# Last cross attention: two ScalarE copies moved ahead of passes, and the turn of threshold rows moved up by three row scores

## The chip, the cores and the metric

One core of a Trainium2 chip runs the whole kernel. The time is in device microseconds (us); the time before is 2366.09 us, the median of three runs (2362.43 to 2367.87).

## What is computed

The reference is a perceiver-like network of four layers, each a cross attention, a self attention and a feed-forward part, over x of 256 rows by 256 features and a context of 4096 rows. The change touches the cross attention of the last layer (L3) alone:

```python
Q = _split_heads(x @ Wq.T + bq, N_HEADS)                      # 16 heads of 16 features, 256 queries
K = _split_heads(knowledge_embeddings @ Wk.T + bk, N_HEADS)   # 4096 keys
V = _split_heads(knowledge_embeddings @ Wv.T + bv, N_HEADS)
scores = jnp.einsum('bhsd,bhnd->bhsn', Q, K) / SCALE
topk_scores, topk_indices = jax.lax.top_k(scores, 32)
sparse_weights = jax.nn.softmax(topk_scores, axis=-1)
...
context = jnp.einsum('bhsk,bhskd->bhsd', sparse_weights, sel_V)
```

Each query attends to its 32 best keys of 4096, head by head.

## The kernel before

The block of `largest` (L2153 on) does not gather anything. For each head it finds the 32nd and 33rd largest score of each query, takes a threshold half way between them, and adds the negative threshold to the scores as three more rows of the product. A score below its threshold is then negative, and its weight is made to vanish before values are mixed with weights.

**Two passes over the scores.** The *row pass* puts queries on partitions: `score(n, c)` (L2238) makes one bank of 128 queries by 512 keys. There are 32 rows n (16 heads by 2 tiles of queries) of 8 cuts c each. VectorE takes the 8 largest of each 128-wide set (`candidate`, L2423, four to a cut) and then, in `find` (L2436, L2438), the 33 largest of the candidates: nine finds for row n - 1, laid between the candidates of row n, two to a cut from cut 0 to cut 3 and one in cut 4. The *column pass* puts keys on partitions. It goes in sub-passes j of 512 keys by 256 queries, 8 to a head, 128 in all. For each one:

- `shift(j)` (TensorE, four matmuls, L2252) makes scores minus threshold in the pair of banks j % 2. It waits for the exp of sub-pass j - 2, which frees the pair, and in the first of a head for `place` of that head.
- `ease(j)` (ScalarE, L2337) takes Relu(-1e20 x) into `r`. In every fourth sub-pass (3 and 7 of a head) it is a plain copy (L2333), and GpSimd's `pick` (L2397, L2399) does the masking instead.
- `push(j)` (TensorE, L2252 again and L2277) makes the shifted scores again and subtracts `r`, so that scores below the threshold go to minus infinity. Sub-passes 3 and 7 have none.
- `exp(j)` (ScalarE, L2346) writes the weights.
- `mix(j)` (TensorE, L2292) adds values times weights into bank 7; sub-passes 3 and 7 wait for `pick`.

In the last head, from sub-pass 120 (`DIRECT`) on, there is no ease and no push; VectorE's `choose` (L2444) does the masking.

**Per head.** `thresholds(h)` on GpSimd (L2384 to L2390, seven small operations) makes the threshold of 128 x 2 queries in three bf16 parts, once the finds of both rows are done; it stands in GpSimd's order at sub-pass 4 of head h - 1, behind the pick of sub-pass 3. `turn(h)` on TensorE (two transposes, L2246) brings the parts to rows, in one place of the ring of score banks. `place(h)` on ScalarE (L2350) copies the rows into the stacked queries. `put(h)` on ScalarE (L2354) copies the finished mix of a head out of bank 7; mix(0) of the next head waits for it, since it writes the same bank.

**The ring.** Row scores and turns share banks 4 to 6. `place_of(i)` numbers score i in the ring and leaves out the places that `turn_at(h)` gives to turns. `free_ring` (L2221 on) makes TensorE wait until the user three places back has been read: VectorE's candidates for a score, ScalarE's place for a turn.

**The order of the work is written out by hand.** TensorE runs a loop over `at`, each with a pair of sub-passes x, x + 1 (x = 2 (at - 7)), the mixes of x - 4 and x - 3, and four row scores:

```python
shift(x); score(n, c); shift(x + 1); mix(x - 4); mix(x - 3)
score(n, c + 1); push(x); score(n, c + 2); push(x + 1); score(n, c + 3)
```

The turn of head h comes at the end of the `at` that has sub-passes 6 and 7 of head h - 1. ScalarE runs over the same pairs: both eases, then both exps; `put` of the head before between eases and exps at sub-pass 4, and `place` of the next head behind both exps at sub-pass 6. SP loads the stacked keys of a head into one of four buffers once the exps of the head four back are done.

Of the kernel before, what the change touches and what calls it, by code (L numbers as in the profile page):

```python
# [32 lines left out]
NH = 16  # L33
# [2119 lines left out]
def largest(core, oT, qs, qd, kd, values, scale):  # L2153
# [19 lines left out]
    PER = ST // 4  # L2173
    SUBS = NH * PER
    DIRECT = SUBS - PER
    LAG = 7
# [11 lines left out]
    halves = lambda ap: ap.rearrange("p (a b) -> p a b", b=BANK)  # L2188


    turn_at = lambda h: 4 * (4 * h + LAG) + h
    place_of = lambda i: i + max(0, i // 4 - LAG + 4) // 4
    ring = lambda at: core.bank[4 + at % 3]
    turned_in = lambda h: ring(turn_at(h)).bitcast(BF16)[0:ROWS_M, 0:T]
    with core.scratch() as flags:
        missed, again, total = flags("missed", [P, NT]), flags("again", [P, 1], mybir.dt.int32), flags("total", [P, 1])
        adder = flags("adder", [P, 32])
        with core.scratch() as sb:
# [13 lines left out]
            with core.block() as block:  # L2212
# [8 lines left out]
                def _(pe):  # L2221
                    def free_ring(at):

                        if at < 0:
                            return
                        turns = sum(turn_at(h) < at for h in range(NH))
                        if any(turn_at(h) == at for h in range(NH)):
                            pe.wait_ge(*placed.reached(turns + 1))
                        else:
                            pe.wait_ge(*topped.reached(min(NT * CUT, at - turns + 1)))  # L2230

                    def score(n, c):
                        h, t = divmod(n, TT)
                        i = n * CUT + c
                        if t == 0 and c == 0:
                            pe.wait_ge(*stack_in[h % KEYS].reached(16 * STACK_DMAS * (h // KEYS + 1)))
                        free_ring(place_of(i) - 3)
                        nc.tensor.matmul(ring(place_of(i)), qs[0:STACK, h, t * P:(t + 1) * P],  # L2238
                                         ks[0:STACK, h % KEYS, c * BANK:(c + 1) * BANK], start=True, stop=True).then_inc(*scored.step())

                    def turn(h):

                        pe.wait_ge(*split.reached(h + 1))
                        free_ring(turn_at(h) - 3)
                        for t in range(TT):
                            last = nc.tensor.transpose(turned_in(h)[:, t * P:(t + 1) * P], m3[:, h % 2, t, :], core.ident16[:])  # L2246
                        last.then_inc(*turned.step())
# [9 lines left out]
                    def shift(j):  # L2257

                        h, i = divmod(j, PER)
                        if i == 0:  # L2260
                            pe.wait_ge(*placed.reached(h + 1))
                        if j == 0:
                            pe.wait_ge(*ones_in.reached(1))
                        if j >= 2:
                            pe.wait_ge(*weighed.reached(j - 1))
                        if j - 2 >= DIRECT:
                            pe.wait_ge(*chosen.reached(j - 1 - DIRECT))
                        keys_by_queries(j, lambda k: True, True).then_inc(*shifted.step())

                    def push(j):  # L2270

                        if j == 0:
                            pe.wait_ge(*negated.reached(1))
                        pe.wait_ge(*eased.reached(j + 1))
                        keys_by_queries(j, lambda k: k % 2 == 0, False)
                        for k in range(2):
                            last = nc.tensor.matmul(pair(j)[:, k, :], minus[:], r[:, j % 2, k * BANK:(k + 1) * BANK],  # L2277
                                                    start=False, stop=True)
                        last.then_inc(*pushed.step())

                    def mix(j):
                        h, i = divmod(j, PER)
                        if by_pool(j):
                            pe.wait_ge(*picked.reached(picks(j) + 1))
                        elif by_push(j):
                            pe.wait_ge(*weighed.reached(j + 1))
                        else:
                            pe.wait_ge(*chosen.reached(j + 1 - DIRECT))
                        if i == 0 and h >= 1:
                            pe.wait_ge(*out_.reached(h))  # L2290
                        for k in range(4):
                            last = nc.tensor.matmul(core.bank[7][32 * k:32 * k + 32, 0:T], vp[:, 4 * i + k, h * VW:h * VW + 32],  # L2292
                                                    pT[:, j % HELD, k * T:(k + 1) * T], start=i == 0, stop=i == PER - 1)
                        last.then_inc(*mixed.step())
# [4 lines left out]
                    for at in range(SUBS // 2 + LAG + 2):  # L2299
                        n, c = at // 2, 4 * (at % 2)  # L2300
                        x = 2 * (at - LAG)
                        if 0 <= x < SUBS:
                            shift(x)
                        if n < NT:
                            score(n, c)
                        if 0 <= x < SUBS:
                            shift(x + 1)
                        if 4 <= x < SUBS + 4:
                            mix(x - 4)
                            mix(x - 3)  # L2310
                        if n < NT:
                            score(n, c + 1)
                        if 0 <= x < SUBS and by_push(x):
                            push(x)
                        if n < NT:
                            score(n, c + 2)
                        if 0 <= x < SUBS and by_push(x + 1):
                            push(x + 1)
                        if n < NT:
                            score(n, c + 3)  # L2320
                        h, behind = divmod(at - LAG + 1, 4)
                        if behind == 0 and 0 <= h < NH:
                            turn(h)

                @block.scalar
                def _(act):
                    def ease(j):

                        act.wait_ge(*shifted.reached(j + 1))
                        if by_pool(j):  # L2330
                            if picks(j) >= 2:
                                act.wait_ge(*picked.reached(picks(j) - 1))
                            nc.scalar.copy(halves(y[:, picks(j) % 2, :]), pair(j)).then_inc(*eased.step())  # L2333
                        else:
                            if pushes(j) >= 2:
                                act.wait_ge(*pushed.reached(pushes(j - 1)))
                            nc.scalar.activation(halves(r[:, j % 2, :]), pair(j), ACT.Relu, scale=-STEEP).then_inc(*eased.step())  # L2337

                    def exp(j):
                        if by_push(j):  # L2340
                            act.wait_ge(*pushed.reached(pushes(j) + 1))
                        else:
                            act.wait_ge(*shifted.reached(j + 1))
                        if j >= HELD:
                            act.wait_ge(*mixed.reached(j - HELD + 1))
                        nc.scalar.activation(halves(pT[:, j % HELD, :]), pair(j), ACT.Exp, scale=scale).then_inc(*weighed.step())  # L2346

                    def place(h):
                        act.wait_ge(*turned.reached(h + 1))
                        nc.scalar.copy(qs[STACK:STACK + ROWS_M, h, :], turned_in(h)).then_inc(*placed.step())  # L2350

                    def put(h):
                        act.wait_ge(*mixed.reached((h + 1) * PER))
                        nc.scalar.copy(strips[:, h * T:(h + 1) * T], core.bank[7][:, 0:T]).then_inc(*out_.step())  # L2354

                    stack_queries(act, qs, qd, queries_in)
                    for v in range(values.early, ST):
                        values.keep(act, v, banks=(0, 1))
                    place(0)
                    for x in range(0, SUBS, 2):  # L2360
                        h, i = divmod(x, PER)
                        for j in (x, x + 1):
                            if j < DIRECT:
                                ease(j)
                        if i == 4 and h >= 1:
                            put(h - 1)
                        for j in (x, x + 1):
                            exp(j)
                        if i == PER - 2 and h + 1 < NH:
                            place(h + 1)  # L2370
                    put(NH - 1)

                @block.gpsimd
# [386 lines left out]
```

## Time and profile before

| | |
|---|---|
| median of 3 runs | 2366.09 us |
| the profiled execution's own time | 2366.64 us |
| its span | 2364.9 us |
| mean granted TensorE clock | 0.86 |
| TensorE matmul busy | 76% |
| VectorE busy | 57% |
| ScalarE busy | 44% |
| GpSimd busy | 16% |

Times in rows are microseconds from the start of the span. PE is TensorE (PEld its weight loads), DVE VectorE, ACT ScalarE, POOL GpSimd, SP SyncE; L2346 is line 2346 of the kernel. PEclk is the granted TensorE clock as a share of 2.4 GHz. A row of the timeline gives start, duration, engine, line, operation, out<-in with shapes, the count of instructions merged into it, and in brackets how long the engine sat idle before it and what ended that. "psum" is any bank. The block that the change touches lies between about 1690 and 2109 us; three of the four cross attentions use other code.

### The profile page before, as it was taken

The page shows a single profiled execution, that of the slowest core. Times are in us where ns is not written, and L with a number is a line of the kernel's source. Part 1 is how long each engine was busy: PE and PEld are TensorE (multiplying, and loading weights), DVE is VectorE, ACT ScalarE, POOL GpSimd, SP SyncE. Part 2 cuts the span into 40 slices and gives each one's busy share as a digit, 9 for nine tenths or more (in the row PEclk, how much of TensorE's full clock was granted, in tenths as well). Part 3 has the DMA queues.
Part 4 walks back from the last instruction along what each step waited for, and adds up shares of the span by engine and source line. Part 5 has one row for each costly group of instructions (what it writes and reads, how often), then busy time and mean ns, then how long its engine had stood idle before and what let it go on. Part 6 is the DMA issues. An engine that isn't in the chain of part 4 may idle for free. (4 is left out here: it accounts for less than half of the span.)

```text
span 2364.9 us, 31899 instructions
## 1 busy us (share of the span) xinstructions
PE 1796.8 (76%) x11528; PEld 1051.6 (44%) x11528; DVE 1353.4 (57%) x3366; ACT 1042.7 (44%) x1595; POOL 388.7 (16%) x245
## 2 busy tenths in 40 slices
PE   4558998947479995399968999458778888865499
PEld 3433443536234444288633443225434444433388
DVE  4948881649388823322348881233698888846500
ACT  1435666515356661011335666112246666642232
POOL 2670000003610000000050000000234444420000
PEclk9879998769699995599989998678879999986799
DMA  4172310011643101423272310522601112000332
GB/s 120 58 150 53 55 28 19 1 34 34 150 77 55 28 1 46 158 94 141 63 160 56 55 28 1 218 80 69 139 14 35 34 28 41 15 2 2 107 102 81
DMA packets 97454, 155.52 MB, mean 66 GB/s; under 512 B 19573, under 2 KB 80840, under 8 KB 90763
## 3 DMA queue, kind: packets, MB, share of 16 engines
q1 hardware_dynamic: 96523, 150.28, 24.6%
q10 hardware_dynamic: 768, 3.15, 0.9%
q8 instruction: 93, 1.52, 0.3%
q14 instruction: 70, 0.57, 0.1%
HBM read 126.39 MB, written 27.00 MB: 65 GB/s over the span
## 5 line engine op out<-in xcount | busy, mean ns | idle before, releaser
L1507 PE MATMUL psum<-area,ctxT 128*128 128x256 f32 x512 | 148.3, 429 | 41.1 <-PEq L97 40.1
L2252 PE MATMUL psum<-I-16503qs,I-16508ks 99*128 99x256 bf16 x872 | 142.7, 290 | 46.8 <-ACT I-16503qs L2350 25.2
L2346 ACT ACTIVATE I-16521pT<-psum 128x1024 f32<-128x1024 f32 x128 | 127.5, 1023 | 110.0 <-PE psum L2277 104.1
L1682 ACT ACTIVATE I-11860pT<-psum 128x1024 f32<-128x1024 f32 x128 | 131.1, 1024 | 63.7 <-PE psum L1626 62.0
L1682 ACT ACTIVATE I-6308pT<-psum 128x1024 f32<-128x1024 f32 x128 | 131.1, 1024 | 63.0 <-PE psum L1626 61.3
L1682 ACT ACTIVATE I-1118pT<-psum 128x1024 f32<-128x1024 f32 x128 | 131.1, 1024 | 62.8 <-PE psum L1626 61.1
L1507 PEld LDWEIGHTS psum<-area,ctxT 128*128 128x128 f32 x512 | 110.6, 219 | 78.6 <-issue 57.5
L2423 DVE MAX8 I-16509cand<-psum 128x8 f32<-128x128 f32 x512 | 119.0, 285 | 32.7 <-PE psum L2238 31.7
L1710 DVE TENSOR_REDUCE I-11861pm<-psum 128x1 f32<-128x512 f32 x192 | 122.3, 686 | 24.7 <-PE psum L1603 24.7
L1710 DVE TENSOR_REDUCE I-6309pm<-psum 128x1 f32<-128x512 f32 x192 | 122.3, 686 | 23.7 <-PE psum L1603 23.7
L1710 DVE TENSOR_REDUCE I-1119pm<-psum 128x1 f32<-128x512 f32 x192 | 122.3, 686 | 23.4 <-PE psum L1603 23.4
L2423 DVE MAX8 ctxT<-psum 128x8 f32<-128x128 f32 x512 | 117.2, 286 | 28.7 <-PE psum L2238 28.1
L2252 PEld LDWEIGHTS psum<-I-16503qs,I-16508ks 99*128 99x128 bf16 x872 | 81.4, 103 | 116.9 <-ACT I-16521pT L2346 54.2
L2238 PE MATMUL psum<-I-16508ks,I-16503qs 96*128 96x512 bf16 x256 | 104.4, 427 | 20.5 <-DVE ctxT L2423 11.0
L2397 POOL TENSOR_SCALAR I-16520y<-I-16520y 128x1024 f32<-128x1024 f32 x30 | 83.2, 2772 | 174.0 <-ACT I-16520y L2333 174.0
L2292 PE MATMUL psum<-I-16521pT,I-16026vp 128*32 128x256 f32 x1024 | 78.7, 430 | 22.1 <-ACT ctxT L2354 22.1
L2337 ACT ACTIVATE I-16519r<-psum 128x1024 bf16<-128x1024 f32 x90 | 88.9, 1025 | 11.2 <-PE psum L2252 11.2
L1639 PE MATMUL psum<-I-11860pT,I-11431vp 128*32 128x256 f32 x1024 | 82.6, 393 | 0.7 <-ACT I-11860pT L1682 0.5
L1519 POOL MEMSET I-11431vp<- 128x512 f32 (+1 forms) x2 | 1.4, 770 | 496.9 <-POOLq L97 496.9
L1639 PE MATMUL psum<-I-6308pT,I-5503vp 128*32 128x256 f32 x1024 | 82.4, 393 | 0.7 <-ACT I-6308pT L1682 0.5
L1639 PE MATMUL psum<-I-1118pT,I-190vp 128*32 128x256 f32 x1024 | 82.2, 392 | 0.7 <-ACT I-1118pT L1682 0.5
L1626 PE MATMUL psum<-I-11858qs,I-11859ks 99*128 99x256 bf16 x512 | 79.5, 278 | 1.8 <-DVE I-11858qs L1727 1.8
(661 smaller groups left out, 3710.6 us busy)
## 6 DMA issues: line engine op xcount, KB each, us to landing
I-15059up_w<-in_L_ffn_w SPq DMA_DIRECT2D x8, 1024.0 KB, 11.6
I-15060down_w<-in_L_ffn_w SPq DMA_DIRECT2D x8, 1024.0 KB, 11.3
I-29189up_w<-in_L_ffn_w SPq DMA_DIRECT2D x8, 1024.0 KB, 5.0
I-29190down_w<-in_L_ffn_w SPq DMA_DIRECT2D x8, 1024.0 KB, 7.6
I-10323up_w<-in_L_ffn_w1T SPq DMA_DIRECT2D x8, 896.0 KB, 4.6
I-10324gated_w<-in_L_ffn_w3T SPq DMA_DIRECT2D x8, 896.0 KB, 7.0
I-10325down_w<-in_L_ffn_w2T SPq DMA_DIRECT2D x8, 896.0 KB, 9.5
key_parts<-I-256part SPq DMA_DIRECT2D x48, 128.0 KB
```

The source lines that it names most:

```text
L1507: last = nc.tensor.matmul(bank[:, 0:D], self.core.ctxT[:, k, i * P:(i + 1) * P], self.w[:, k, :], start=k == 0, stop=k == DT - 1)
L1626: last = nc.tensor.matmul(core.bank[2 * (i % 2) + h // 2][:, (h % 2) * T:(h % 2 + 1) * T], ks[:, head % RING, k * P:(k + 1) * P], qs[:, he ...
L1639: last = nc.tensor.matmul(core.bank[7][32 * h:32 * h + 32, 0:T], values.vp[:, k, at:at + 32], pT[:, i % 2, h * T:(h + 1) * T], start=k == ...
L1682: nc.scalar.activation(pT[:, i % 2, :].rearrange("p (a b) -> p a b", b=BANK), core.psum[:, 2 * (i % 2):2 * (i % 2) + 2, :], ACT.Exp, scale ...
L1710: nc.vector.tensor_reduce(pm[:, h * TT + t, c:c + 1], core.bank[4 + i % 3], AX.X, ALU.max).then_inc(*top.step())
L2238: nc.tensor.matmul(ring(place_of(i)), qs[0:STACK, h, t * P:(t + 1) * P], ks[0:STACK, h % KEYS, c * BANK:(c + 1) * BANK], start=True, stop= ...
L2252: last = nc.tensor.matmul(pair(j)[:, k // 2, (k % 2) * T:(k % 2 + 1) * T], ks[:, h % KEYS, (4 * i + k) * P:(4 * i + k + 1) * P], qs[:, h, ...
L2292: last = nc.tensor.matmul(core.bank[7][32 * k:32 * k + 32, 0:T], vp[:, 4 * i + k, h * VW:h * VW + 32], pT[:, j % HELD, k * T:(k + 1) * T], ...
L2337: nc.scalar.activation(halves(r[:, j % 2, :]), pair(j), ACT.Relu, scale=-STEEP).then_inc(*eased.step())
L2346: nc.scalar.activation(halves(pT[:, j % HELD, :]), pair(j), ACT.Exp, scale=scale).then_inc(*weighed.step())
L2397: chain(nc.gpsimd.tensor_scalar(above, above, 0.0, None, ALU.is_ge))
L2423: last = nc.vector.max(cand(n)[:, 8 * j:8 * j + 8], sets[:, a, :, :])
```

## The change

In the ring, the turn of head h takes the place three scores earlier: behind the first of the four row scores of its `at` instead of behind the fourth. TensorE's order follows: score, turn, shift(x + 1). On ScalarE, `put` of the head before goes ahead of the two eases of sub-passes 4 and 5, and `place` of the next head goes ahead of the two exps of sub-passes 6 and 7. No instruction is added, removed or resized.

```diff
-    turn_at = lambda h: 4 * (4 * h + LAG) + h
-    place_of = lambda i: i + max(0, i // 4 - LAG + 4) // 4
+    turn_at = lambda h: 4 * (4 * h + LAG) - 3 + h
+    place_of = lambda i: i + (i + 3 + 16 - 4 * LAG) // 16 if i + 3 >= 4 * LAG else i
...
                         if n < NT:
                             score(n, c)
+                        h, behind = divmod(at - LAG + 1, 4)
+                        if behind == 0 and 0 <= h < NH:
+                            turn(h)
                         if 0 <= x < SUBS:
                             shift(x + 1)
...
                         if n < NT:
                             score(n, c + 3)
-                        h, behind = divmod(at - LAG + 1, 4)
-                        if behind == 0 and 0 <= h < NH:
-                            turn(h)
...
                         h, i = divmod(x, PER)
+                        if i == 4 and h >= 1:
+                            put(h - 1)
                         for j in (x, x + 1):
                             if j < DIRECT:
                                 ease(j)
-                        if i == 4 and h >= 1:
-                            put(h - 1)
+                        if i == PER - 2 and h + 1 < NH:
+                            place(h + 1)
                         for j in (x, x + 1):
                             exp(j)
-                        if i == PER - 2 and h + 1 < NH:
-                            place(h + 1)
                     put(NH - 1)
```

## Rows read from the trace of the kernel before

**Rows 1.** Windows; busy us (x instructions) by engine, then clock, DMA share, GB/s.
```profile
core 0: us, PE busy (x) PEld busy (x) DVE busy (x) ACT busy (x) POOL busy (x), PEclk, DMA share, GB/s
1800.00:1900.00 100.00, 81.61 (x634) 40.74 (x633) 82.56 (x375) 66.88 (x75) 47.33 (x45) 0.93 0.17 33
1892.00:1895.00 3.00, 3.00 (x19) 1.11 (x12) 0.89 (x4) 0.00 (x0) 1.19 (x6) 0.50 0.00 0
```

**Rows 2.** Waits, 1734 to 2108 us: who waited for whom, total, times, longest.
```profile
ACT I-16521pT L2346 <- PE psum L2277: 104.1, 65, 4.1
...
PE psum L2252 <- ACT I-16503qs L2350: 25.2, 16, 2.2
...
PE psum L2292 <- ACT ctxT L2354: 22.1, 14, 1.6
```

**Rows 3.** Timeline of ScalarE, one head from 1882 to 1906 us.
```profile
1882.07 2.11 ACT L2346 ACTIVATE I-16521pT<-psum 128x1024 f32<-128x1024 f32 x2 [0.92 <-PE psum L2277]
...
1887.08 1.94 ACT L2346 ACTIVATE I-16521pT<-psum 128x1024 f32<-128x1024 f32 x2 [1.08 <-PE psum L2277]
...
1890.71 0.40 ACT L2354 COPY ctxT<-psum 128x256 f32<-128x256 f32 x1
1895.19 2.11 ACT L2346 ACTIVATE I-16521pT<-psum 128x1024 f32<-128x1024 f32 x2 [4.08 <-PE psum L2277]
...
1900.20 1.94 ACT L2346 ACTIVATE I-16521pT<-psum 128x1024 f32<-128x1024 f32 x2 [1.08 <-PE psum L2277]
1902.17 0.36 ACT L2350 COPY I-16503qs<-psum 3x256 bf16<-3x256 bf16 x1
...
1906.08 2.11 ACT L2346 ACTIVATE I-16521pT<-psum 128x1024 f32<-128x1024 f32 x2 [0.92 <-PE psum L2277]
```

**Rows 4.** Timeline of the same head, TensorE and GpSimd.
```profile
1884.78 1.07 PE L2292 MATMUL psum<-I-16521pT,I-16026vp 128*32 128x256 f32 x16
...
1888.16 0.61 PE L2252 MATMUL psum<-I-16503qs,I-16508ks 99*128 99x256 bf16 x4 [0.68 <-ACT I-16521pT L2346]
...
1891.26 1.66 PE L2292 MATMUL psum<-I-16521pT,I-16026vp 128*32 128x256 f32 x16 [1.57 <-ACT ctxT L2354]
...
1893.36 0.20 POOL L2390 TENSOR_TENSOR I-16517m<-I-16516rest,I-16517m 128x2 bf16<-128x2 f32 x1
...
1896.74 0.38 PE L2238 MATMUL psum<-I-16508ks,I-16503qs 96*128 96x512 bf16 x1
...
1897.36 0.61 PE L2252 MATMUL psum<-I-16503qs,I-16508ks 99*128 99x256 bf16 x4 [0.24 <-ACT I-16521pT L2346]
```

**Rows 5.** Timeline of ScalarE in head 0, to exp(0) of head 1.
```profile
1744.69 1.94 ACT L2346 ACTIVATE I-16521pT<-psum 128x1024 f32<-128x1024 f32 x2 [0.23 <-PE psum L2277]
...
1749.52 2.12 ACT L2346 ACTIVATE I-16521pT<-psum 128x1024 f32<-128x1024 f32 x2 [1.06 <-PE psum L2277]
...
1754.54 1.94 ACT L2346 ACTIVATE I-16521pT<-psum 128x1024 f32<-128x1024 f32 x2 [1.08 <-PE psum L2277]
...
1762.02 2.13 ACT L2346 ACTIVATE I-16521pT<-psum 128x1024 f32<-128x1024 f32 x2 [2.52 <-PE psum L2277]
```

**Rows 6.** Timeline of VectorE ahead of the sub-passes: first find of two rows in succession.
```profile
1722.19 0.42 DVE L2436 MAX8 I-16511top<-ctxT 128x8 f32<-128x256 f32 x1
...
1731.72 0.43 DVE L2436 MAX8 I-16511top<-ctxT 128x8 f32<-128x256 f32 x1
```

**Rows 7.** Timeline of ScalarE in head 14: exp(0), exp(4), exp(6), and exp(0) of head 15.
```profile
2073.74 2.12 ACT L2346 ACTIVATE I-16521pT<-psum 128x1024 f32<-128x1024 f32 x2 [0.91 <-PE psum L2277]
...
2086.42 1.94 ACT L2346 ACTIVATE I-16521pT<-psum 128x1024 f32<-128x1024 f32 x2 [3.85 <-PE psum L2277]
...
2091.03 1.94 ACT L2346 ACTIVATE I-16521pT<-psum 128x1024 f32<-128x1024 f32 x2 [0.86 <-PE psum L2277]
...
2094.49 1.94 ACT L2346 ACTIVATE I-16521pT<-psum 128x1024 f32<-128x1024 f32 x2 [1.13 <-PE psum L2252]
```

**Rows 8.** Timeline of TensorE at the first turn.
```profile
1732.60 0.61 PE L2238 MATMUL psum<-I-16508ks,I-16503qs 96*128 96x512 bf16 x1 [0.51 <-DVE ctxT L2423]
1734.20 0.37 PE L2246 MATMUL psum<-ident,I-16517m 128*3 128x128 bf16 x2 [0.99 <-DVE ctxT L2423]
```

## The prediction

> **What bounds the kernel now.** The change touches one block of work, from about 1690 to 2109 us, so I read that stretch alone. First the windows [rows 1]: between 1800 and 1900 us no engine is full, VectorE and TensorE both stand at 82%, ScalarE at 67%, and the granted clock is 0.93. Such a picture means a chain that hops between engines. The 3 us window shows what the 0.93 is made of: full clock nearly everywhere and 1.2 GHz (0.50) in one piece of each head. Next the waits [rows 2]: ScalarE waits 104 us for pushes (L2277), TensorE 25 us for the copy of the threshold rows (16 times) and 22 us for the copy of the finished mix (14 times, 1.58 us each). Last, the timeline of one head on ScalarE [rows 3]. I name exp(j) by sub-pass j = 0 to 7 in the head; a row "x2" is exp(j), exp(j+1). exp(0) begins at 1882.07, exp(2) at 1887.08, exp(4) at 1895.19, exp(6) at 1900.20, the next exp(0) at 1906.08: steps of 5.01, 8.11, 5.01 and 5.88, together 24.01 us a head. Two of the steps are long, and each holds one of the moved copies.
>
> **Part 1, the copy of the finished mix (put).** Before, ScalarE does ease(4), ease(5), put, exp(4), exp(5). ease(5) needs shift(5), and on TensorE mix(0), which is the first of the new head and overwrites the strip bank, follows shift(5) at once and waits for put. So TensorE stands until put (1890.71) has ended, and the mix runs at 1891.26 [rows 4], 1.57 us late. Everything up to exp(4) hangs behind it: the score, push(4). From here on TensorE also runs at half clock: 16 mix matmuls take 1.66 us against 1.07 at 1884.78. After, put stands behind exp(3) and ahead of ease(4). Its own wait is for mix(7) of the head before, which TensorE ran at 1884.78 to 1885.85, so it starts when exp(3) has ended, some 1.94 us after exp(2), and has ended 0.40 later, at +2.35. mix(0) is wanted about 2.6 after exp(2) (shift(4) at +1.08, shift(5) some 0.9 later, 0.6 long). The bank is free by then. What the copy costs where it now stands: ease(4) and ease(5) move by 0.4, to end at about +4.1; push(4) wants ease(4) at +3.8, exp(4) comes at +4.8. Covered twice over, by TensorE's mix and by ScalarE's own idle time. How long is the step without the put? Head 0 has none, and shows it: exp(2) 1744.69 to exp(4) 1749.52, 4.83 us, at full clock [rows 5]. Saving 8.11 - 4.83 = 3.28 a head, of which 1.57 is the wait and 1.71 the clock.
>
> **Part 2, the threshold rows (turn and place).** Before, ScalarE does exp(6), exp(7), place, and TensorE's shift(0) of the next head waits for place: it can't start before 0.41 after place's 1902.17 (the copy takes 0.36), whereas an ordinary shift goes 1.08 after the start of the exp that frees its pair of banks (1888.16 against 1887.08) [rows 3, 4]. After, place stands ahead of exp(6), in the 1.08 us that ScalarE waits for push(6) anyway, and costs 0.36 of it. shift(0) then waits for exp(6) alone. That step is the same sequence as exp(2) to exp(4), a pair whose second member goes through GpSimd in front, so I take 4.83 for 5.88: 1.05 a head.
>
> For that the turn (two transposes, 0.27 us at full clock) has to be early too. It now stands on TensorE behind the first row score of its quarter and ahead of shift(7). That score runs 1.55 after exp(4) (1896.74), so the turn is due at +1.76; shift(7) waits for exp(5) until +2.17 (1897.36) in any case. In the gap the turn fits: cost 0, bounds 0 and 0.27 a head. Queued behind it on TensorE are shift(7), mixes 2 and 3, push(6). It waits for two things. GpSimd's split ends at 1893.56, 11.49 after exp(0) [rows 4]; the turn is due 5.01 + 4.83 + 1.76 = 11.60 after it. Slack 0.1, plus the 0.3 before shift(7): the thinnest place of the change. And VectorE must have read the score three ring places back, which it does by about 11.45 in the working below. The renumbered ring also holds a score back by one place while the turn is in it; the last score of that quarter waits for place, which is over by exp(6).
>
> The shift of the ring is only a renumbering; SP's loads of stacked keys hang on exp(7) of an earlier head and are not touched; GpSimd's order is not touched.
>
> **What is late next.** The head becomes 5.01 + 4.83 + 5.01 + 4.83 = 19.68 us. VectorE is the rival bound. Before the sub-passes begin it works without a pause, and one row of scores, 8 cuts with the finds of the row before, takes 1722.19 to 1731.72, 9.53 us, two rows a head 19.06 [rows 6]. That is below 19.68, 97% full. But its load is lumpy: the four cuts with finds cost 1.51 each, the four without 0.8. I walked it against the scores as TensorE issues them (at 1.55, 3.71, 4.81, 5.03, 6.54, 8.56, 9.65 and 10.74 after exp(0), from the same offsets as before) and VectorE falls back 1.5 us in the heavy cuts and catches up in the light ones. Each score finds its ring place free with 0.7 to 0.9 us to spare. So I take 19.68.
>
> **The sum.** Heads 1 to 13 run from exp(0) at 1762.02 to 2073.74 [rows 5, 7], 311.7 us; 13 x 19.68 = 255.8, saving 55.9. The end of head 0 (1754.54 to 1762.02, 7.48) becomes 4.83: 2.65. In head 14 exp(4) comes after 3.85 idle, where the next pair has 0.86 [rows 7]: 3.0. Its last pair to exp(0) of head 15, 3.46, becomes 1.95 (ScalarE free again): 1.5. At the start the first turn moves from 1734.20 to well ahead of the score of 1732.60 [rows 8]; shift(0), 0.8 behind the turn now, would follow that score at once, some 0.5 behind it. That is 1.9 us at TensorE; I take 1.7 at exp(0), since VectorE's ring holds the next scores (bounds 0 and 1.9). Sum 64.8 us. The stage's end starts the next stage, nothing else runs there, so all of it reaches the end. From the profiled execution's 2366.6 us (span 2364.9 and 1.7 around it; 0.5 above the median of the runs shown) that gives **2302 us**.
>
> **The rivals.**
> 1. *The clock still falls once a head.* For it: the fall is there now in every head, and the 1.57 wait is only part of what goes before it. The Trainium skill, "TensorE: Matmul & The Clock Gate", section "A second HAM failure mode: psum-queue depth-cycling", says that a kernel that cycles through PSUM banks can idle in small bits often enough for the clock to swing, with no long gap at all; this loop is of that kind, and by that rule the slow stretch would stay. Against it: head 0 has the same small gaps and no put, and shows the full-clock 4.83; and the 1.61 us stall at place passes without a fall in this head. Price, from the rows: 1.71 x 14 = 24 us, so 2326. Chance 0.15.
> 2. *GpSimd's split or VectorE sets the pace.* If the turn is late by a few tenths beyond its slack, or a score finds its ring place taken, each head costs some 0.3 to 0.9 more: 4 to 13 us, 2306 to 2315. For it: slack of 0.1 and VectorE 97% full. Against: neither chain of times is changed up to that point. Chance 0.14.
> 3. *Slower or nothing: place now waits ahead of two exps.* Before, a late turn held only the next head's shift; split had 7 us of slack. Now it holds shift(7), ScalarE's exp(6) and exp(7), and all mixes. Place: the turn at L2244's wait for split. Each us of lateness costs one a head; it decides from 64.8 / 14 = 4.6 us, where the gain is gone, and at 6 us late the kernel would be 20 us slower, 2386. It needs split to come later than now by that much; its inputs, the finds and the pick of sub-pass 3, sit in the part of the head that keeps its timing. Chance 0.03 for about no change, 0.03 for slower.
> 4. *Only one of the two parts works.* Put alone would leave about 17 us on the table (2319), inside the range. Chance 0.03.
>
> **How the numbers follow.** Forecast 0.62: its own range is 2292 (VectorE's 19.06 a head as floor, 14 x 0.62 = 9 us lower) to 2306 (the turn at 0.27 a head). With rivals 1, 2 and 4 the range reaches to 2326 and leaves out only the last cases. A change of 0.2%, 4.7 us, is what a measurement of this kernel can tell from none. Faster by more: 0.62 + 0.15 + 0.14 + 0.03 = 0.94; within 0.03; slower 0.03.
>
> **What would show it.** Right: exp(2) to exp(4) 4.8 and exp(6) to exp(0) 4.8, no wait of L2292 for L2354, no wait of L2252 for L2350 beyond the first, granted clock close to 1 in 1800 to 1900, VectorE above 95% busy, this stage 65 us shorter, and the stages ahead and behind unchanged. Part 2 wrong: L2246 or its weight load with idle time before it, and ScalarE's place waiting for it. Rival 1: windows of 0.50 in each head with no wait ahead of them. Rival 2: scores (L2238) waiting for VectorE's MAX8, and ScalarE's wait for pushes longer than 1.1 us. The prediction is wrong if the head takes over 21 us.

## The result, and the profile after

The changed kernel takes 2304.43 us, the median of 4 runs (2301.87 to 2305.75), against 2365.78 us before (4 runs). The ratio is 0.9742, with a 95% interval of 0.9726 to 0.9758: 61 us, or 2.6%, less. The forecast was 2302 us with a range of 2292 to 2326. The profiled execution took 2304.3 us, its span is 2302.5 us, 62.4 less than before.

First the timeline of ScalarE for one head, as in [rows 3]. The first row is exp(6) of the head before.

```profile
1869.73 1.94 ACT L2346 ACTIVATE I-16521pT<-psum 128x1024 f32<-128x1024 f32 x2 [0.69 <-PE psum L2277]
...
1874.57 2.11 ACT L2346 ACTIVATE I-16521pT<-psum 128x1024 f32<-128x1024 f32 x2 [1.06 <-PE psum L2277]
...
1879.58 1.94 ACT L2346 ACTIVATE I-16521pT<-psum 128x1024 f32<-128x1024 f32 x2 [1.08 <-PE psum L2277]
1881.40 0.38 ACT L2354 COPY ctxT<-psum 128x256 f32<-128x256 f32 x1
...
1884.41 2.11 ACT L2346 ACTIVATE I-16521pT<-psum 128x1024 f32<-128x1024 f32 x2 [0.79 <-PE psum L2277]
...
1888.37 0.36 ACT L2350 COPY I-16503qs<-psum 3x256 bf16<-3x256 bf16 x1
1889.42 1.94 ACT L2346 ACTIVATE I-16521pT<-psum 128x1024 f32<-128x1024 f32 x2 [0.69 <-PE psum L2277]
```

exp(0) 1874.57, exp(2) 1879.58, exp(4) 1884.41, exp(6) 1889.42: steps of 5.01, 4.83, 5.01, and 4.84 from exp(6) 1869.73 to exp(0). The head is 19.69 us instead of 24.01. Both copies now stand inside idle time that ScalarE had anyway: the wait in front of exp(4) is 0.79 and the one in front of exp(6) 0.69, where other pairs have 1.08.

The same stretch on TensorE and GpSimd, as in [rows 4]: the first mixes of the new head, GpSimd's last step of the split, the first score of the last quarter, the turn and shift(7).

```profile
1882.11 1.07 PE L2292 MATMUL psum<-I-16521pT,I-16026vp 128*32 128x256 f32 x16
...
1885.85 0.20 POOL L2390 TENSOR_TENSOR I-16517m<-I-16516rest,I-16517m 128x2 bf16<-128x2 f32 x1
1885.96 0.38 PE L2238 MATMUL psum<-I-16508ks,I-16503qs 96*128 96x512 bf16 x1
1886.27 0.27 PE L2246 MATMUL psum<-ident,I-16517m 128*3 128x128 bf16 x2
...
1886.58 0.61 PE L2252 MATMUL psum<-I-16503qs,I-16508ks 99*128 99x256 bf16 x4
```

The mix has no wait for put and runs at full clock. The split ends at 1886.05, the turn runs at 1886.27, 1.86 after exp(4), and shift(7) goes 2.17 after exp(4), as before. So the split is in time for the turn, and the turn holds nothing up.

The waits from 1730 to 2050 us, against [rows 2] (who waited for whom: total, times, longest), and the window of [rows 1]:

```profile
ACT I-16521pT L2346 <- PE psum L2277: 53.8, 59, 2.1
...
PEld psum L2246 <- POOL I-16517m L2390: 4.9, 14, 0.8
```

```profile
1800.00:1900.00 100.00, 89.96 (x748) 45.45 (x755) 97.79 (x458) 80.29 (x91) 59.84 (x56) 1.00 0.20 41
```

ScalarE's wait for pushes has halved, and no wait of L2292 for L2354 or of a matmul of L2252 for L2350 is left in the list. The second row is idle time of the turn's weight load, 0.32 us in an ordinary head; the point on part 2 below shows that it isn't lost to the split. The granted clock is 1.00 and VectorE is 97.8% busy.

Where did the 62.4 us of the span come from? The block itself, from the memset that opens it (1687.82 before, 1686.00 after) to the first copy behind it (2109.14 before, 2043.89 after), is 63.4 us shorter. The work ahead of it, which no edit touched, took 1.8 less, and the work behind it 2.9 more. That last piece can be seen at once in the next attention; TensorE before and after:

```profile
2169.40 1.97 PE L254 MATMUL psum<-area,I-27987yT 128*128 128x256 f32 x8 [3.08 <-PEq L97]
2172.08 1.53 PE L338 MATMUL psum<-I-27989k,I-27988q 128*128 128x256 f32 x6 [0.71 <-PEq L97]
```

```profile
2103.96 2.90 PE L254 MATMUL psum<-area,I-27987yT 128*128 128x256 f32 x8 [3.68 <-PEq L97]
2107.57 3.75 PE L338 MATMUL psum<-I-27989k,I-27988q 128*128 128x256 f32 x8 [0.71 <-PEq L97]
```

The same eight matmuls take 1.97 us in one execution and 2.90 in the other; the mean granted clock over 13 us around them is 1.00 before and 0.74 after. Traces of kernels that are equal up to the block differ in just this way: it opened anywhere from 1683.0 to 1690.6 us. The stretch behind the block, whose code is also the same, took 255.3 to 260.1 us. I read the experiments below by the length of a head, from exp(0) to the next exp(0), for that reason; among the heads of one kernel that keep the full clock it mostly agrees to 0.01 us.

### The profile page after: what moved, and what is told of

Its sections match the earlier page's. It is cut to its first block and busy times, and to the rows that moved or that the text cites. A ratio compares the mean times of both kernels' runs of the same rounds, so it can differ in the third digit from the quotient of the medians.

```text
span 2302.5 us, 31869 instructions
## 1 busy us (share of the span) xinstructions
PE 1771.4 (77%) x11498; PEld 1042.2 (45%) x11528; DVE 1344.4 (58%) x3366; ACT 1040.3 (45%) x1595; POOL 389.2 (17%) x245
## 3 DMA queue, kind: packets, MB, share of 16 engines
q1 hardware_dynamic: 96523, 150.28, 25.2%
## 5 line engine op out<-in xcount | busy, mean ns | idle before, releaser
L1682 ACT ACTIVATE I-1118pT<-psum 128x1024 f32<-128x1024 f32 x128 | 131.0, 1023 | 63.4 <-PE psum L1626 61.7
L2252 PE MATMUL psum<-I-16503qs,I-16508ks 99*128 99x256 bf16 x872 | 133.7, 276 | 32.2 <-ACT I-16521pT L2346 27.0
L2252 PEld LDWEIGHTS psum<-I-16503qs,I-16508ks 99*128 99x128 bf16 x872 | 75.9, 98 | 100.0 <-ACT I-16521pT L2346 55.6
L2423 DVE MAX8 I-16509cand<-psum 128x8 f32<-128x128 f32 x512 | 113.7, 280 | 3.5 <-PE psum L2238 3.5
L2238 PE MATMUL psum<-I-16508ks,I-16503qs 96*128 96x512 bf16 x256 | 99.6, 409 | 18.8 <-DVE ctxT L2423 11.2
L1626 PE MATMUL psum<-I-1116qs,I-1117ks 99*128 99x256 bf16 x512 | 79.2, 278 | 1.8 <-DVE I-1116qs L1727 1.8
```

The lines of the kernel that those rows point to most:

```text
L1626: last = nc.tensor.matmul(core.bank[2 * (i % 2) + h // 2][:, (h % 2) * T:(h % 2 + 1) * T], ks[:, head % RING, k * P:(k + 1) * P], qs[:, he ...
L1682: nc.scalar.activation(pT[:, i % 2, :].rearrange("p (a b) -> p a b", b=BANK), core.psum[:, 2 * (i % 2):2 * (i % 2) + 2, :], ACT.Exp, scale ...
L2252: last = nc.tensor.matmul(pair(j)[:, k // 2, (k % 2) * T:(k % 2 + 1) * T], ks[:, h % KEYS, (4 * i + k) * P:(4 * i + k + 1) * P], qs[:, h, ...
L2423: last = nc.vector.max(cand(n)[:, 8 * j:8 * j + 8], sets[:, a, :, :])
```

## The experiments

The theory is that of the prediction: each copy took its own wait away; the chain of exp, shift, mix, score, push sets the head at 19.69; VectorE stands just behind it; the turn fits in with almost no slack. The rivals are the clock as a thing of its own, and VectorE as the bound. A kernel given without a ratio ran once.

### Each part alone

The first kernel moves put only.

```diff
+                        if i == 4 and h >= 1:
+                            put(h - 1)
                         for j in (x, x + 1):
                             if j < DIRECT:
                                 ease(j)
-                        if i == 4 and h >= 1:
-                            put(h - 1)
```

> Only put is moved; turn and place stand as before. Theory (each part takes its own wait away, and the clock falls only where put's wait stands): exp(2) to exp(4) 4.83 us, exp(6) to exp(0) still 5.88, head 20.73, granted clock near 1.0, 14 x 3.28 less some 1.5 in head 14, so about 2321 us. Rival (the clock falls once a head whatever wait goes before it, here at place's wait): head about 22.4, about 2345 us.

2327.48 us, ratio 0.9841 (0.9819 to 0.9863), 6.5 us more than expected. Of heads 1 to 13 ten take 20.74, as the theory says. In two the clock fell behind place's wait: one takes 22.37, the other 22.21 with 0.16 more in the head behind it. Head 0, which also has this wait, has a fall too (22.02). A window with one such fall, and the stretch behind it:

```profile
1884.00:1907.00 23.00, 19.13 (x148) 9.56 (x150) 20.18 (x94) 16.62 (x20) 12.06 (x13) 0.93 0.17 36
1907.00:1927.00 20.00, 17.67 (x148) 9.11 (x150) 18.80 (x88) 15.30 (x18) 11.16 (x11) 1.00 0.21 41
```

So the theory's size is right for eleven heads and the rival's for two. The trace of before had shown a fall behind place's wait as well, in head 0, which has no put: the granted clock is 0.50 from 1758.5 to 1761.9, and exp(6) to exp(0) takes 7.48 instead of 5.88 [rows 5].

The second kernel is the changed one with put back behind the eases; turn, ring and place stay moved.

> Only turn and place are moved; put stands as before. Theory: exp(6) to exp(0) 4.83 us, exp(2) to exp(4) still 8.11 with the slow stretch in it, head 22.96; with the start, head 0 and the tail some 20 us less than before, about 2346 us, and the two parts add up to the whole change. Rival (the two waits together make the clock fall, so either part alone brings it back): exp(2) to exp(4) 6.4, about 2323 us.

2338.52 us, ratio 0.9888 (0.9869 to 0.9908), 7.5 us less than expected. The heads take either 22.98 or 21.34, 7 and 6 of 13. In the short ones put's wait is there, and the clock does not fall. ScalarE and then TensorE in one of those:

```profile
1833.89 1.94 ACT L2346 ACTIVATE I-16521pT<-psum 128x1024 f32<-128x1024 f32 x2 [1.08 <-PE psum L2277]
...
1840.38 2.11 ACT L2346 ACTIVATE I-16521pT<-psum 128x1024 f32<-128x1024 f32 x2 [2.45 <-PE psum L2277]
```

```profile
1838.07 1.07 PE L2292 MATMUL psum<-I-16521pT,I-16026vp 128*32 128x256 f32 x16 [1.58 <-ACT ctxT L2354]
```

exp(2) to exp(4) is 6.49 with a wait of 1.58 and a mix at full clock, 1.07. Against 8.11 before that measures the two shares of put's step directly: 1.66 for the wait and 1.62 for the clock. The rival had 6.4 for the step, and was right in six heads. The two parts save 36.2 and 25.2 us against the 2363.70 us of before on that chip, together 61.4; both together save 61.4 (2365.78 less 2304.43). That this is the same is luck: in the traces heads 1 to 13 become 38.9 and 22.8 us shorter, 61.6 together, against 55.7 in the changed kernel, since six heads of the second kernel do without the fall.

### The turn

The third kernel has ScalarE's new order for both copies, but TensorE's order and ring as before. Put is moved as in the first kernel; the rest of the edit:

```diff
                         for j in (x, x + 1):
                             if j < DIRECT:
                                 ease(j)
+                        if i == PER - 2 and h + 1 < NH:
+                            place(h + 1)
                         for j in (x, x + 1):
                             exp(j)
-                        if i == PER - 2 and h + 1 < NH:
-                            place(h + 1)
```

> ScalarE's order as in the change, but TensorE's turn and the ring as before, so the turn comes 0.5 us after the time at which exp(6) starts. Theory (the turn had to move for place to be free of cost): ScalarE's place waits for the turn, exp(6) comes 1.25 us later, head about 20.95, about 2322 us. Rival (the early turn is not needed, something else covers the wait): head 19.7, 2304 us.

2327.32 us. ScalarE stands at place:

```profile
1858.62 0.36 ACT L2350 COPY I-16503qs<-psum 3x256 bf16<-3x256 bf16 x1 [1.88 <-PE psum L2246]
1859.01 1.94 ACT L2346 ACTIVATE I-16521pT<-psum 128x1024 f32<-128x1024 f32 x2
```

1.88 of idle time is 1.19 more than the 0.69 that is there anyway; the head is 20.88, and 22.4 to 22.5 in three heads with a fall of the clock. In this kernel the moved place costs more (1.19 over the 19.69) than it saves (1.05): put alone makes 20.74. Moving place is worth nothing here without moving the turn.

Then the slack of the turn. In two kernels GpSimd has more to do ahead of each split, in one two steps and in the other eight:

```diff
                         chain(nc.gpsimd.tensor_tensor(g, last, first, ALU.subtract))
+                        for _ in range(2):
+                            chain(nc.gpsimd.tensor_tensor(g, last, first, ALU.subtract))
```

> The changed kernel with two more small GpSimd operations in front of each split, about 0.53 us. Theory (the turn has about 0.3 us of slack before shift(7) wants TensorE): head longer by about 0.25, about 2308 us. Rival (GpSimd has room here): head 19.7, 2304 us.

> The changed kernel with eight more small GpSimd operations in front of each split, about 2.1 us. Theory (past the slack a late split costs one for one): head longer by about 1.8, 21.5, about 2330 us. Rival (VectorE's backlog or ScalarE's idle time takes a part of it up): head under 21.0, under 2323 us.

The heads take 19.98 us with two steps: 0.29 more, as the theory says. The time of 2313.39 us is 5 more than I gave; head 0 had a fall of the clock (21.72 against 19.59), and the block opened 3.1 us later than in the changed kernel. With eight steps the time is 2342.07 us, 12 over the forecast. The turn and, behind it, the copy of ease(7) show the delay. TensorE, then ScalarE:

```profile
1864.23 0.27 PE L2246 MATMUL psum<-ident,I-16517m 128*3 128x128 bf16 x2 [1.97 <-POOL I-16517m L2392]
```

```profile
1865.09 1.01 ACT L2333 COPY I-16520y<-psum 128x1024 f32<-128x1024 f32 x1 [1.72 <-PE psum L2252]
1866.13 0.36 ACT L2350 COPY I-16503qs<-psum 3x256 bf16<-3x256 bf16 x1
```

The shortest heads take 21.63, 1.94 more, and every second one 22.8 to 23.2, with a fall of the clock. The split ends 0.56 us later with two steps and 2.21 with eight; less the 0.29 and the 1.94 that leaves 0.27 of slack both times. Beyond it lateness costs one for one, as the prediction's third rival had it, and where it makes TensorE idle for 2 us it costs the clock too, 1.1 to 1.6 more in every second head. That was in neither expectation.

### A short wait at put

```diff
-                        if i == 4 and h >= 1:
-                            put(h - 1)
-                        for j in (x, x + 1):
-                            if j < DIRECT:
-                                ease(j)
+                        if x < DIRECT:
+                            ease(x)
+                        if i == 4 and h >= 1:
+                            put(h - 1)
+                        if x < DIRECT:
+                            ease(x + 1)
```

> The changed kernel with put between ease(4) and ease(5), so that mix(0) waits about 0.55 us. Theory (a short wait costs its own length and the clock stays up): head about 20.25, clock near 1.0, about 2312 us. Rival (any wait at this place brings the slow stretch with it): 1.7 us a head more, head about 21.9, about 2335 us.

2315.21 us. ScalarE's exp(2), put and exp(4):

```profile
1867.96 1.94 ACT L2346 ACTIVATE I-16521pT<-psum 128x1024 f32<-128x1024 f32 x2 [1.08 <-PE psum L2277]
...
1870.69 0.39 ACT L2354 COPY ctxT<-psum 128x256 f32<-128x256 f32 x1
...
1873.53 2.11 ACT L2346 ACTIVATE I-16521pT<-psum 128x1024 f32<-128x1024 f32 x2 [1.52 <-PE psum L2277]
```

The step is 5.57, 0.74 more than 4.83, of which TensorE's wait for put is 0.66. The head is 20.43 and the clock 1.00, but for one head of 21.96. A short wait costs about its length, and the theory holds for twelve heads of thirteen; my 0.55 was 0.1 low for the wait and 0.2 for the step.

### Which bound is next

Both bounds lie close: VectorE is 97.8% busy in the changed kernel. The first kernel takes work from VectorE, three of four match-and-replace steps of each row (the edit of the check for a second pass is left out below). The second adds work to it.

```diff
-    FINDS = 2 * ROUNDS + 1
+    FINDS = 2 * ROUNDS + 1 - 3
...
-                        i = k // 2
+                        i = k // 2 if k < 2 else k - 1
...
-                        if k % 2 == 0:
+                        if k != 1:
```

```diff
+                            if n >= 1 and n < NT and j in (21, 25, 29):
+                                nc.vector.max(spare[:, 8 * j:8 * j + 8], cand(n - 1))
```

> The changed kernel leaves out three of the four match-and-replace steps of each row (so the thresholds are wrong and the check for a second pass is switched off); VectorE has 2.3 us less to do in a head, 16.8 of 19.7. Theory (the chain of exp, shift, mix, score and push sets the pace): head 19.6 to 19.7, 2302 to 2305 us. Rival (VectorE, 97.8% busy, sets it): head 18.5 or less, under 2292 us.

> The changed kernel with three more 8-largest operations over the candidates in each row on VectorE, 1.0 us a row, 2.0 a head. Theory (VectorE's floor of 19.06 lies just below the head): it becomes 21.04 and sets the pace, head about 21.0, and about 4 us more at the start: about 2326 us. Rival (the chain sets the pace with room to spare): head 19.7 to 20.0, under 2310 us.

With less work, and with more:

```profile
1800.00:1900.00 100.00, 90.86 (x761) 45.87 (x759) 88.72 (x398) 80.52 (x91) 59.48 (x61) 1.00 0.21 41
```

```profile
1800.00:1900.00 100.00, 86.30 (x720) 43.37 (x712) 100.00 (x458) 75.82 (x86) 54.54 (x54) 1.00 0.20 40
```

With less to do VectorE falls to 88.7% and the head stays at 19.70: the chain sets it, and the 97.8% only says that a second bound lies close below. The time falls all the same, to 2294.54 us, below what I expected of the theory; I had left out that the rows ahead of the first sub-passes are VectorE's alone: place of head 0 comes at 1725.35, 4.5 us earlier than in the changed kernel's trace, 1.7 of it from ahead of the block. Of the other 5.2 us of the span 0.6 lie in head 0, 1.4 in head 14, where the changed kernel's trace has a fall of the clock and this one has none, and 3.3 behind the block. With 2.0 us more a head VectorE is 100% busy, the head is 21.02 and the time 2324.83 us: VectorE's own load is 21.02 - 1.98 = 19.04, which is the 19.06 read from [rows 6].

### Shortening the chain

If the chain sets the head, one of the two mixes can leave it:

```diff
                         if 4 <= x < SUBS + 4:
                             mix(x - 4)
-                            mix(x - 3)
                         if n < NT:
                             score(n, c + 1)
                         if 0 <= x < SUBS and by_push(x):
                             push(x)
+                        if 4 <= x < SUBS + 4:
+                            mix(x - 3)
```

> The changed kernel with the second mix of each pair moved behind the first push, which takes 0.54 us out of the way between shift(x + 1) and push(x). Theory (the chain sets the pace, and VectorE stands 0.6 us a head behind it): head falls from 19.69 to VectorE's 19.06 to 19.3, 2295 to 2300 us. Rival (VectorE's lumps or the ring already set the pace): head 19.7, 2304 us; a third way, the second push is late by the same 0.54 and takes it back: head 19.7 with exp(1) late.

2298.27 us, ratio 0.9712 (0.9696 to 0.9729), heads of 19.32. That looked like VectorE's floor, at 99.7% busy. The next kernel takes VectorE's load away from this one as well.

> The kernel with the second mix behind the first push, and three match-and-replace steps of each row left out as in the run with fewer finds (wrong thresholds, second pass switched off); VectorE has 16.8 us to do in a head. Theory (with the mix behind the push VectorE has become the bound, at 19.32 us a head): without its load the head falls to what the chain and ScalarE allow, 17.7 to 18.5 us. Rival (the 19.32 is still the chain): head 19.3.

```profile
1862.66 1.94 ACT L2347 ACTIVATE I-16521pT<-psum 128x1024 f32<-128x1024 f32 x2 [0.26 <-PE psum L2277]
...
1867.07 1.02 ACT L2347 ACTIVATE I-16521pT<-psum 128x1024 f32<-128x1024 f32 x1 [0.63 <-PE psum L2277]
1868.83 1.02 ACT L2347 ACTIVATE I-16521pT<-psum 128x1024 f32<-128x1024 f32 x1 [0.74 <-PE psum L2277]
```

```profile
1800.00:1900.00 100.00, 97.00 (x768) 43.98 (x778) 90.28 (x404) 82.26 (x94) 59.62 (x62) 1.00 0.20 41
```

The head is still 19.32 us, at 90% of VectorE (2291.93 us in all). The theory fell: it is the chain again, in part by the third way named for the run before. The steps from exp(2) to exp(4) and from exp(6) to exp(0) are 4.40 instead of 4.84, but the other two are 5.25 instead of 5.01, so a good half of the gain is taken back. exp(0) comes early, but exp(1) comes 1.76 after it instead of 1.09, since the mix now delays the second push (the last two rows: 1867.07 and 1868.83, and 0.74 of wait). VectorE was busy for 99.7% of the time in the kernel before this one and was not the bound there either.

The last two runs set this kernel beside the changed one on the same chip.

> The changed kernel again, on the same chip as the next one, as the base of the comparison: 2304 us, heads of 19.69.

> The kernel with the second mix behind the first push again. Theory: 13 heads at 19.32 instead of 19.69, about 5 us less than the changed kernel, 2299 us. Rival (the difference seen before was the spread between runs): the same as the changed kernel within 2 us.

The changed kernel has 2300.85 us (2299.24 to 2307.30) and a ratio of 0.9729 (0.9710 to 0.9748); the mix behind the push has 2298.17 us (2295.28 to 2301.04) and 0.9711 (0.9694 to 0.9728). In the traces its heads are shorter without exception, 19.32 against 19.70, which is 13 x 0.38 = 5 us; in whole times the difference is 6 us in one set and 3 in the other, and the intervals overlap. It is the fastest kernel of this study that leaves nothing out, by a margin that the whole times alone don't prove.

## Why the prediction was right, point by point

**Part 1, put.** The step from exp(2) to exp(4) was to fall from 8.11 to 4.83 and did, to 4.83. The reasoning by head 0, which has no put, carried over whole. Put ended 2.20 after exp(2) (2.35 expected), and mix(0) went at 2.53. The division of the 3.28 into 1.57 for the wait and 1.71 for the clock came out as 1.66 and 1.62.

**Part 2, turn and place.** The step from exp(6) to exp(0) was to fall from 5.88 to 4.83; measured 4.84. The turn was to be due 1.76 after exp(4) with 0.1 us of slack to the split and 0.3 to shift(7), 0.4 in all. It ran at 1.86, and shift(7) was not late. The 0.1 isn't the split's. In the kernel with fewer finds, in a head whose exp(0) is at 1849.82, the split ends 11.41 after exp(0) instead of 11.48, and the turn runs 11.70 after exp(0) in both kernels:

```profile
1861.03 0.20 POOL L2390 TENSOR_TENSOR I-16517m<-I-16516rest,I-16517m 128x2 bf16<-128x2 f32 x1
1861.52 0.28 PE L2246 MATMUL psum<-ident,I-16517m 128*3 128x128 bf16 x2
```

With two steps added to the split, where the turn does wait for it, the turn starts 0.05 after the split's end; in the changed kernel 0.22 lie between them. TensorE starts the turn 0.31 behind the score ahead of it, and not 0.21 as the prediction had it. The whole slack was smaller than the 0.4: the added steps on GpSimd give 0.27. It was enough.

**VectorE next.** The floor of 19.06 below the chain's 19.68 was right to a few hundredths, shown from both sides, and the ring held no score up for long enough to move an exp.

**The sum.** Of the block's terms, heads 1 to 13 were to save 55.9; exp(0) at 1756.40 to exp(0) at 2012.43 is 256.0 against 311.7, 55.7. The end of head 0 gave 2.64 (2.65). The start gave some 1.6 (1.7): exp(0) comes at 1736.80 instead of 1739.71, 2.9 earlier, of which 1.3 was there before the first turn. One term came out too large. Head 14, here from exp(0) on:

```profile
2012.43 2.11 ACT L2346 ACTIVATE I-16521pT<-psum 128x1024 f32<-128x1024 f32 x2 [1.06 <-PE psum L2277]
...
2017.22 1.94 ACT L2346 ACTIVATE I-16521pT<-psum 128x1024 f32<-128x1024 f32 x2 [0.86 <-PE psum L2277]
...
2023.41 1.94 ACT L2346 ACTIVATE I-16521pT<-psum 128x1024 f32<-128x1024 f32 x2 [2.14 <-PE psum L2277]
...
2028.03 3.77 ACT L2346 ACTIVATE I-16521pT<-psum 128x1024 f32<-128x1024 f32 x4 [0.47 <-PE psum L2277]
```

exp(4) comes 6.19 after exp(2) and not some 4.9: the wait is gone, but in this execution the clock falls at this place after all (the mix behind exp(2), TensorE's row below, takes 1.94), and the term is 1.7 instead of 3.0.

```profile
2019.93 1.94 PE L2292 MATMUL psum<-I-16521pT,I-16026vp 128*32 128x256 f32 x16
```

It is not a property of the place. The trace of the changed kernel run again has the same waits of TensorE there (1.11 and 0.30 in front of the two shifts), and no fall: exp(4) comes 4.61 after exp(2), which makes the term 3.1 up to exp(6). ScalarE, then TensorE:

```profile
2014.60 1.94 ACT L2346 ACTIVATE I-16521pT<-psum 128x1024 f32<-128x1024 f32 x2 [0.86 <-PE psum L2277]
...
2019.21 1.94 ACT L2346 ACTIVATE I-16521pT<-psum 128x1024 f32<-128x1024 f32 x2 [0.57 <-PE psum L2277]
```

```profile
2017.13 1.07 PE L2292 MATMUL psum<-I-16521pT,I-16026vp 128*32 128x256 f32 x16
```

In the first execution the tail made part of that good: from exp(6) of head 14 to the start of the last copy it is 15.2 us and was 17.4, 2.2 less, where I had 1.5. All terms together are 63.9 against 64.8. Between 63.9 and the span's 62.4 stand 1.3 us won ahead of the first turn and 2.9 lost behind the block, both in code that no edit touched. In the second execution the terms add up to 65.3. So the sum stands to about 1 us, and how close the whole time came is in part luck, since the stretches outside the block move by several us by themselves. By its own working the range's lower end is 2293 (2302 less 9), not 2292.

**The rivals.** The clock (0.15) did not stay down in the changed kernel: 1.00 in all of heads 1 to 13. The Trainium skill, "TensorE: Matmul & The Clock Gate", section "A second HAM failure mode: psum-queue depth-cycling", tells of a loop that cycles through banks and in which small gaps made the clock swing. In this trace the gaps of about 0.7 us in front of the shifts stay in every head from 1 to 13, and no swing comes with them. But the experiments show that I had tied the fall too closely to put's wait. The same 1.6 us wait passes with and without a fall, at put (6 of heads 1 to 13 without, 7 with) as at place (11 without, 2 with). The slower rival's mechanism is real, one for one beyond the slack; its condition was just not met.

## What to carry to other kernels

In a hand-ordered loop, find the copies that another engine waits for and put them into the idle time that their own engine has anyway; look first for a pair of steps in the same trace that lacks the copy, since its length is the forecast. Move what produces the copy's input as well, or the wait only changes its engine: here place moved without its turn cost 1.19 us a head for the 1.05 it saved. A busy share of 98% isn't proof of a bound; a shorter pass of the loop with work taken off that engine would be.

## What the runs showed of the hardware

A wait of TensorE of 1.6 us, of the same length at the same place of the loop, was followed by 1.2 GHz in some heads and by full clock in others of the same execution (22.98 and 21.34 us a head). Each fall behind such a wait costs about 1.63 us. In the kernel before it came in each of heads 1 to 13, and there it looked like a property of the wait. What decides it I can't say from these runs; only that it came in no head from 1 to 13 of the changed kernel, whose waits are 0.8 us at most, in one of 13 with a wait of 0.66 added at put, and in every second one with 2 us at the turn. In head 14 two executions of the changed kernel differ, one with a fall and one without, behind the same waits.

Two executions can also differ by some microseconds in parts whose code is the same: the block opened between 1683.0 and 1690.6 us in the traces of this study, and eight matmuls behind it took 1.97 or 2.90.
